# Two blocks of ScalarE's program change places in one sweep of a graph layer: the means of a pair of columns and the squares of the next product

## The chip, the core and the metric

The kernel runs on one core of one Trainium2 chip. The metric is the device time of one execution in microseconds (us). Five engines work side by side, each with its own list of instructions in a fixed order, and semaphores between them: TensorE (PE, matmuls and transposes), VectorE (DVE), ScalarE (ACT), GpSimd (POOL, which here issues indirect DMAs, that is gathers and scatters by a list of rows) and SyncE (SP, which here issues plain DMAs). ACT issues a few plain DMAs too.

## What is computed

Two layers of a graph network over 100,000 nodes with 256 features each, then a residual sum and a layer norm. The edge list holds 125,000 edges sorted by target; 100,000 of them are each node's edge to itself.

```python
def _sage_conv(x, src, dst, Wl, bl, Wr, num_nodes):
    agg = jax.ops.segment_sum(x[src], dst, num_segments=num_nodes)
    cnt = jax.ops.segment_sum(jnp.ones((src.shape[0],), x.dtype), dst, num_segments=num_nodes)
    mean = agg / jnp.maximum(cnt, 1.0)[:, None]
    out = mean @ Wl.T + bl + x @ Wr.T
    norm = jnp.linalg.norm(out, axis=-1, keepdims=True)
    return out / jnp.maximum(norm, EPS)
...
h = _sage_conv(x, src, dst, W1l, b1l, W1r, n)
h = jax.nn.relu(h)
h = _sage_conv(h, src, dst, W2l, b2l, W2r, n)
...
x = _layernorm(x + h, axis=-1)
```

## The kernel before

A node whose only edge is the one to itself needs no gather: its mean is its own row, so each layer is one product with Wl + Wr. The **sweep** (`dense_and_first`) treats all nodes that way. It goes through the nodes in 65 rounds of 3 slots of 512 rows; a round has six **steps** k = 0 to 5, each for 256 rows. In step k, PE makes the first-layer product of the next step (`layer_1`, into `ps_z1a` or `ps_z1b`), the second-layer product of this one (`layer_2`, into `ps_z2a` or `ps_z2b`), and at the end transposes the new `h_tile` into `ps_hT`. ACT copies `ps_hT` to `hT`, makes `h_tile` (relu with a scale), takes a root (`deviation`), and computes sums of squares of `ps_z1` (`squares_1`, L902 and the root L905) and of `ps_z2` (`squares_2`, L868 and L873). DVE turns the roots into scales, adds the residual and normalises the rows that are stored.

The nodes with other edges are done in 28 **blocks** of 8 **columns**, a column being 128 edges, one per partition. In rounds 11 to 39 the sweep carries one block per round beside the dense work (`with_columns`); the tables say in which step. For column pairs j = 0, 2, 4, 6:

```python
SUM = {0: (0, 1), 1: (2,), 2: (3,), 3: (4, 5), 4: (6,), 5: (7,)}
TURN = {1: 0, 3: 2, 4: 4, 6: 6}
MULTIPLY = {2: 0, 4: 2, 5: 4, 7: 6}
FINISH = {3: 0, 5: 2, 6: 4, 8: 6}
```

SUM is DVE's summing of gathered rows (`column_sum`). TURN is ACT's `mean` of two columns (L475), after it the two DMAs of `store_own` (L886), and PE's transposes of `mean` and `own` into `ps_colT` (L483, L485). MULTIPLY is ACT's copy of `ps_colT` to `colT` (L492), PE's products into `ps_col` (L501, L503), and ACT's squares of them (`norms`, L512 and L516). FINISH is DVE's `inverse_norms` (`col_rn`) and ACT's `finish` (L894), which writes `col_out`. Keys of 6 and more fall in steps 0, 1, 2 of the next round. So TURN stands in steps 0, 1, 3 and 4, and products of columns stand ahead of the transposes on PE only in steps 1 and 4; in steps 0 and 3 there are none.

Beside this a second loop turns once per block. POOL issues 32 indirect DMAs per block: 8 that gather records of edges (L761), then for each column a gather of `gathered` (L772), one of `own` (L774) and a scatter into a table, `redirect` (L776). At the end of step 2 DVE runs `records` (`block_end`, k == RECORDS), which reads the gathered records (L997 is its first instruction) and prepares the indices of the next block. It waits until every scatter of `redirect` has landed, since it overwrites their indices, and POOL waits for what it makes:

```python
dve.wait_ge(rec_got, 16 * CB * i + 16 * CB)
dve.wait_ge(r_put, 16 * CB * i)
```

SP's queue carries, for each slot, a refill of `xT_tile` (L711), the store of `h_tile` (L690), a refill of `x_tile` (L710) and the store of `o_tile` (L695), 512 KB each, and the stores of `col_out` (L704), 128 KB each.

After the sweep `second_layer` treats the 28 blocks again for layer 2. The order of everything is written out by hand; there is no scheduler.

Of the kernel before, what the change touches and what calls it, by code (L numbers as in the profile page):

```python
# [47 lines left out]
TURN = {1: 0, 3: 2, 4: 4, 6: 6}  # L48
# [318 lines left out]
def alone_wait(eng, sem, value, mark):  # L367


    eng.wait_ge(sem, value)  # L370
    eng.sem_inc(mark)  # L371
# [181 lines left out]
def dense_and_first(nc, stack, v, b):  # L553
# [10 lines left out]
    def pb(name):  # L564
# [32 lines left out]
    col = column_steps(  # L597
        nc, v, b, s, W["w1l_sb"], W["w1r_sb"], 0, one_bank=True)
# [13 lines left out]
    def loops(eng, step, finale=None, passes=None, between=None, block_end=None, alone=None):  # L612


        nb, n1, np = counts(eng)

        def with_passes(i, early):
            for k in range(PAIRS):
                step(i, k, early=early)
                if passes:  # L620
                    passes(i, k)

        with_passes(0, True)
        with eng.If(np > 1):
            with eng.Fori(0, np - 1) as i:
                with_passes(i + 1, False)
        for k in range(PAIRS):
            step(np, k)
            if between:
                between(k)  # L630
        def with_columns(i, now, before):

            for k in range(PAIRS):
                step(i, k, now, before)
                if block_end and now is not None:
                    block_end(k, now, nb)

        with_columns(np + 1, 0, None)
        with eng.If(n1 > 1):
            with eng.Fori(0, n1 - 1) as i:  # L640
                with_columns(np + 2 + i, i + 1, i)
        with_columns(np + 1 + n1, None, n1 - 1)
        with eng.Fori(np + 2 + n1, TRI) as i:
            for k in range(PAIRS):
                step(i, k)
        step(TRI, 0)
        if finale:
            finale()
        if alone:
            with eng.If(nb > n1):  # L650
                with eng.Fori(n1, nb) as i:
                    alone(i)
                    if block_end:
                        for k in range(PAIRS):
                            block_end(k, i, nb)
        return nb

    def beside(stage, k, now, before):

        found = []  # L660
        if now is not None and k in stage:
            found.append((now, stage[k]))
        if before is not None and k + PAIRS in stage:
            found.append((before, stage[k + PAIRS]))
        return found

    def delayed(eng, i, k, by, early, work):

        if k >= by or not early:
            work()  # L670

    def is_tail(i):
        return isinstance(i, int) and i == TRI

    with nc.Block() as block:
# [179 lines left out]
        @block.scalar  # L855
        def _(act):
            act.sem_inc(s["mean_made"], 2)
            act.sem_inc(s["drained"], 2)

            act.sem_inc(z2_rooted, 1)  # L860
            act.sem_inc(y_rooted, 3)

            def squares_2(i, k, par):

                u = PAIRS * i + k
                act.wait_ge(z2_made, u)
                for r in range(2):
                    last = se.activation(junk2[:, par, r, :], ps_z2[par][:, r, :], ACT.Square,  # L868
                                         accum_out=ss2[:, r:r + 1])
                last.then_inc(z2_squared, 1)  # L870
                act.wait_ge(z2_squared, u)
                act.wait_ge(z2_normed, u)
                se.activation(rt2[par][:], ss2[:], ACT.Sqrt).then_inc(z2_rooted, 1)  # L873

            def deviation(i, k, par):

                act.wait_ge(y_aggr, PAIRS * i + k)
                act.wait_ge(y_rstd, PAIRS * i + k)
                se.activation(rt3[:], mv[:, par, :, 1], ACT.Sqrt, bias=v["ln_eps"][:, 0:1]).then_inc(y_rooted, 1)

            def store_own(i, j, columns=2):

                for q in range(CB - 1 - j, CB - 1 - j - columns, -1):
                    rows = P * CB * i + P * (1 + q) if columns == 2 else 0
                    act.wait_ge(s["own"][q], 16 * i + 16)
                    act.dma_start(self_x[bass.ds(rows, P), :], b["own"][:, q, 0:D]).then_inc(own_stored[q], 16)  # L886

            def finish(i, j, columns=2):

                act.wait_ge(s["normed"], CB // 2 * i + j // 2 + 1)  # L890
                for n in range(columns):
                    q = CB - 1 - j - n
                    act.wait_ge(s["stored"][q], 16 * i)
                    se.activation(b["col_out"][:, q, :], b["ps_col"][n], ACT.Relu,  # L894
                                  scale=b["col_rn"][:, n:n + 1]).then_inc(s["drained"], 1)

            def squares_1(i, k):

                u = PAIRS * i + k
                act.wait_ge(z1_made, u + 1)  # L900
                for r in range(2):
                    last = se.activation(junk1[:, r, :], ps_z1[k % 2][:, r, :], ACT.Square, accum_out=ss1[:, r:r + 1])  # L902
                last.then_inc(z1_squared, 1)
                act.wait_ge(z1_squared, u + 1)
                se.activation(rt1[:], ss1[:], ACT.Sqrt).then_inc(z1_rooted, 1)  # L905

            def copy_hT(u):

                act.wait_ge(hT_made, u)
                se.copy(hT[:].rearrange("p r h c -> p (r h c)"), ps_hT[:].rearrange("p r c -> p (r c)")).then_inc(hT_copied, 1)  # L910

            def step(i, k, now=None, before=None, early=False):
                u = PAIRS * i + k
                delayed(act, i, k, 1, early, lambda: copy_hT(u))
                act.wait_ge(z1_normed, u + 1)
                if k % 2 == 0:
                    act.wait_ge(h_out[k // 2], 16 * i)
                for r in range(2):
                    last = se.activation(ht[k // 2][:, 2 * (k % 2) + r, :], ps_z1[k % 2][:, r, :], ACT.Relu,
                                         scale=rn1[:, r:r + 1])  # L920
                last.then_inc(h_made, 1)
                for block, j in beside(FINISH, k, now, before):
                    finish(block, j)
                delayed(act, i, k, 3, early, lambda: deviation(i, k, (k + 1) % 2))
                for block, j in beside(MULTIPLY, k, now, before):
                    col["copy_transposed"](act, block, j)
                    col["copy_transposed"](act, block, j + 1)
                if k < PAIRS - 1 and not is_tail(i):
                    squares_1(i, k + 1)
                elif k == PAIRS - 1:  # L930
                    squares_1(i + 1, 0)
                for block, j in beside(TURN, k, now, before):
                    col["mean"](act, block, j)
                    col["mean"](act, block, j + 1)
                    store_own(block, j)
                delayed(act, i, k, 1, early, lambda: squares_2(i, k, (k + 1) % 2))
                for block, j in beside(MULTIPLY, k, now, before):
                    col["norms"](act, block, j)

            def alone(i):  # L940
                for pair in range(0, CB, 2):
                    for j in (pair, pair + 1):
                        col["mean"](act, i, j)
                        col["copy_transposed"](act, i, j)
                    store_own(i, pair)
                    col["norms"](act, i, pair)
                    finish(i, pair)

            def finale():
                copy_hT(LASTU + 1)  # L950
                deviation(TRI, 1, 0)
                squares_2(TRI, 1, 0)
                deviation(TRI, 2, 1)
                deviation(TRI, 3, 0)

            squares_1(0, 0)
            nb = loops(act, step, finale, alone=alone)
            col["mean"](act, nb, 0)
            col["copy_transposed"](act, nb, 0)
            store_own(nb, 0, 1)  # L960
            col["norms"](act, nb, 0, 1)
            finish(nb, 0, 1)
            for q in range(CB):
                alone_wait(act, own_stored[q], 16 * nb + 16 * (q == CB - 1), v["mark"])
# [506 lines left out]
```

## Time and profile before

| | us |
|---|---|
| median of 3 runs | 3161.48 (3160.25 to 3169.12) |
| the profiled execution's own time | 3169.93 |
| its span | 3167.8 |
| sweep without columns and the preparation | 0 to 386 |
| sweep with columns | 386 to about 1762 |
| sweep without columns | about 1762 to 2430 |
| second layer | to the end |

Over the whole span PE is busy 89%, DVE 73%, ACT 69% and POOL 51%. A busy share is an average over these stages. What matters below is the sweep with columns, and there which wait ends last on each engine. In the lists of instructions in order of time, the first number is the start, the second the duration, both in us, and the brackets at a line's end hold the idle time of that engine just ahead of it and what ended it. A line with no brackets came right behind the one before it.

### The profile page before, as it was taken

What the parts mean: (1) busy time and instruction counts of PE and PEld (TensorE: products, weight loads), DVE (VectorE), ACT (ScalarE), POOL (GpSimd) and SP (SyncE); (2) the same over time, 40 slices, a digit from 0 to 9 for tenths busy, and PEclk for the clock granted to TensorE, in tenths of its full rate; (3) what the DMA queues carried; (4) which work ended last, traced back from release to release, by engine and by line L of the source; (5) the groups of instructions that cost most, each with busy time, mean ns of one, the idle gap of its engine ahead of it and who ended that gap; (6) DMA issues with size and microseconds to landing.
All of it is one profiled execution on the core that took longest, in us unless ns stands there. A gap on an engine that the chain in (4) does not pass through costs nothing. (4 is left out here: it accounts for less than half of the span.)

```text
span 3167.8 us, 66159 instructions
## 1 busy us (share of the span) xinstructions
PE 2809.5 (89%) x14271; PEld 2366.8 (75%) x14458; DVE 2326.0 (73%) x8913; ACT 2190.4 (69%) x8065; POOL 1618.8 (51%) x1765
## 2 busy tenths in 40 slices
PE   0999979999998999998999999999996878787886
PEld 0777768787887878787887888888885766666665
DVE  4899857676767767666767777777776777777775
ACT  0777757777777777776777777777775666666665
POOL 1000176666666666666666554451001677677665
PEclk9999989999999999999999999999998999999998
DMA  4566656776776766676775767767775445555553
GB/s 162 186 219 223 220 181 220 219 232 201 233 239 194 231 227 220 216 239 193 233 238 190 250 239 244 243 239 250 243 238 176 142 146 166 158 165 164 158 165 103
DMA packets 309503, 649.79 MB, mean 205 GB/s; under 512 B 63915, under 2 KB 180491, under 8 KB 308824
## 3 DMA queue, kind: packets, MB, share of 16 engines
q1 hardware_dynamic: 211056, 506.86, 47.1%
q0 software_dynamic: 64896, 111.94, 13.1%
q10 hardware_dynamic: 33512, 30.57, 2.9%
q8 instruction: 12, 0.20, 0.0%
q14 instruction: 27, 0.22, 0.0%
HBM read 354.98 MB, written 300.99 MB: 207 GB/s over the span
## 5 line engine op out<-in xcount | busy, mean ns | idle before, releaser
L761 POOL DMA_INDIRECT got<-edge_records,e_idx x232 | 223.5, 963 | 562.2 <-DVE e_idx L988 492.2
L483 PE MATMUL ps_colT<-ident,mean 128*128 128x128 f32 x900 | 193.5, 299 | 247.5 <-ACT mean L475 247.5
L816 PE MATMUL ps_z1b<-w1s_sb,xT_tile 128*128 128x256 f32 x1560 | 372.6, 382 | 4.6 <-issue 1.7
L816 PE MATMUL ps_z1a<-w1s_sb,xT_tile 128*128 128x256 f32 x1568 | 371.9, 380 | 1.6
L816 PE MATMUL ps_z2a<-w2s_sb,hT 128*128 128x256 f32 x1568 | 370.4, 379 | 3.1 <-issue 1.3
L816 PE MATMUL ps_z2b<-w2s_sb,hT 128*128 128x256 f32 x1560 | 368.5, 379 | 3.1 <-ACT hT L910 0.3
L483 PEld LDWEIGHTS ps_colT<-ident,mean 128*128 128x128 f32 x900 | 113.4, 149 | 315.3 <-ACT mean L475 307.4
L816 PEld LDWEIGHTS ps_z2a<-w2s_sb,hT 128*128 128x128 f32 x1568 | 298.2, 190 | 55.3
L816 PEld LDWEIGHTS ps_z2b<-w2s_sb,hT 128*128 128x128 f32 x1560 | 296.7, 190 | 55.1
L816 PEld LDWEIGHTS ps_z1b<-w1s_sb,xT_tile 128*128 128x128 f32 x1560 | 300.6, 193 | 39.5
L816 PEld LDWEIGHTS ps_z1a<-w1s_sb,xT_tile 128*128 128x128 f32 x1568 | 299.1, 191 | 38.1
L512 ACT ACTIVATE col_junk<-ps_col 128x256 bf16<-128x256 f32 x450 | 168.6, 380 | 223.8 <-PE ps_col L503 223.8
L425 DVE SCALAR_TENSOR_TENSOR acc<-acc,cur,gathered 128x257 f32<-128x257 f32 x448 | 215.0, 480 | 133.2 <-DMA gathered<-h_all,get_idx 123.1
L1055 DVE TENSOR_SCALAR o_tile<-o_tile,mv,rstd 128x256 f32<-128x256 f32 x782 | 295.7, 420 | 14.4
L1040 DVE BATCH_NORM_STATS2 stats<-o_tile 128x6 f32<-128x256 f32 x782 | 294.5, 419 | 13.5
L1348 ACT ACTIVATE col_out<-col_out,shift,rstd 128x256 f32<-128x256 f32 x225 | 122.9, 593 | 231.9 <-DVE shift L1413 231.2
L1243 POOL DMA_INDIRECT gathered<-h_all,get_idx x224 | 226.0, 1009 | 109.1 <-issue 80.3
L1249 POOL DMA_INDIRECT out<-col_out,put_idx x224 | 231.0, 1031 | 78.2 <-issue 69.7
L776 POOL DMA_INDIRECT redirect<-slot_i,put_i x224 | 231.6, 1034 | 68.3 <-issue 65.0
L792 POOL DMA_INDIRECT r_got<-redirect,r_idx x224 | 214.2, 956 | 89.5 <-issue 67.0
L772 POOL DMA_INDIRECT gathered<-x,src_i x224 | 220.0, 982 | 68.3 <-issue 67.1
L774 POOL DMA_INDIRECT own<-x,dst_i x224 | 216.1, 965 | 68.2 <-issue 65.5
(174 smaller groups left out, 7130.6 us busy)
## 6 DMA issues: line engine op xcount, KB each, us to landing
xT_tile<-xT SPq DMA_DIRECT2D x195, 512.0 KB, 5.4
x_tile<-x SPq DMA_DIRECT2D x195, 512.0 KB
h_all<-h_tile SPq DMA_DIRECT2D x195, 512.0 KB
out<-o_tile SPq DMA_DIRECT2D x195, 512.0 KB
self_x<-own ACTq DMA_DIRECT2D x225, 128.0 KB
h_all<-col_out SPq DMA_DIRECT2D x225, 128.0 KB
own<-h_all SPq DMA_DIRECT2D x225, 128.0 KB
x_own<-self_x SPq DMA_DIRECT2D x225, 128.0 KB
```

The source lines that it names most:

```text
L425: ve.scalar_tensor_tensor(b["acc"][par][:], b["acc"][1 - par][:], cur[:, 2, q:q + 1], b["gathered"][:, q, :], ALU.mult, ALU.add).then_inc( ...
L483: te.transpose(b["ps_colT"][buf][:, h, :], b["mean"][buf][:, h * P:(h + 1) * P], ident[:])
L761: nc.gpsimd.indirect_dma_start(got[:, q, :], None, v["recs"], bass.IndirectOffsetOnAxis(v["e_idx"][:, q:q + 1], 0)).then_inc(rec_got, 16)
L772: nc.gpsimd.indirect_dma_start(b["gathered"][:, q, 0:D], None, x, bass.IndirectOffsetOnAxis(v["src_i"][:, q:q + 1], 0)).then_inc(s["gather ...
L774: nc.gpsimd.indirect_dma_start(b["own"][:, q, 0:D], None, x, bass.IndirectOffsetOnAxis(v["dst_i"][:, q:q + 1], 0)).then_inc(s["own"][q], 16)
L776: nc.gpsimd.indirect_dma_start(v["redirect"], bass.IndirectOffsetOnAxis(v["put_i"][:, q:q + 1], 0), v["slot_i"][:, q:q + 1], None, bounds_ ...
L792: nc.gpsimd.indirect_dma_start(r_got[:, q:q + 1], None, v["redirect"], bass.IndirectOffsetOnAxis(r_idx[:, q:q + 1], 0)).then_inc(r_found, 16)
L816: last = te.matmul(z[:, r, :], aT[:, r, h, :], w[:, h, :], start=False, stop=(r == 1 and h == H - 1))
L1040: last = ve.bn_stats(stats[:, r, :], ot[t][:, j + r, :])
L1055: last = ve.tensor_scalar(ot[t][:, j + r, :], ot[t][:, j + r, :], mv[:, par, r, 0:1], rstd[:, r:r + 1], ALU.subtract, ALU.mult)
L1243: nc.gpsimd.indirect_dma_start(b["gathered"][:, q, 0:D], None, table, bass.IndirectOffsetOnAxis(get_idx[j // HB][:, q % HB:q % HB + 1], 0) ...
L1249: nc.gpsimd.indirect_dma_start(out, bass.IndirectOffsetOnAxis(put_idx[j // HB][:, q % HB:q % HB + 1], 0), b["col_out"][:, q, :], None, bou ...
```

## The change

In ACT's step, the loop over TURN (two means and the two DMAs of `store_own`) moves ahead of `squares_1`. No instruction is added or taken out. It concerns the four steps of each block that have a TURN entry, so 112 steps in all.

```diff
                 for block, j in beside(MULTIPLY, k, now, before):
                     col["copy_transposed"](act, block, j)
                     col["copy_transposed"](act, block, j + 1)
+                for block, j in beside(TURN, k, now, before):
+                    col["mean"](act, block, j)
+                    col["mean"](act, block, j + 1)
+                    store_own(block, j)
                 if k < PAIRS - 1 and not is_tail(i):
                     squares_1(i, k + 1)
                 elif k == PAIRS - 1:
                     squares_1(i + 1, 0)
-                for block, j in beside(TURN, k, now, before):
-                    col["mean"](act, block, j)
-                    col["mean"](act, block, j + 1)
-                    store_own(block, j)
                 delayed(act, i, k, 1, early, lambda: squares_2(i, k, (k + 1) % 2))
```

ACT in step 0 of the loop over blocks, before the change, from `finish` to the first mean (L902 and L905 are `squares_1`; ISA and REGISTER_ALU rows prepare the waits):

```order
241 L894 ACTIVATE col_out<-ps_col,col_rn 128x256 x2
242 L879 ACTIVATE rt<-mv,ln_eps 128x2
243 L900 REGISTER_ALU
244 L902 ACTIVATE junk,ss<-ps_z1b 128x256 x2
245 L905 ACTIVATE rt<-ss 128x2
246 L473 ISA
247 L474 REGISTER_ALU
248 L475 ACTIVATE mean<-sum,inv 128x256
```

The same place with the change:

```order
241 L894 ACTIVATE col_out<-ps_col,col_rn 128x256 x2
242 L879 ACTIVATE rt<-mv,ln_eps 128x2
243 L473 ISA
244 L474 REGISTER_ALU
245 L475 ACTIVATE mean<-sum,inv 128x256
246 L473 REGISTER_ALU
247 L474 REGISTER_ALU
248 L475 ACTIVATE mean<-sum,inv 128x256
```

The first mean now follows `deviation` (L879) directly, and `squares_1` stands behind both means and the two DMAs.

ACT in step 3 of the first round with columns (the step that follows `records`), as a difference, - before and + with the change:

```order
 L894 ACTIVATE col_out<-ps_col,col_rn 128x256 x2
 L879 ACTIVATE rt<-mv,ln_eps 128x2
-L900 REGISTER_ALU
-L902 ACTIVATE junk,ss<-ps_z1a 128x256 x2
-L905 ACTIVATE rt<-ss 128x2
 L475 ACTIVATE mean<-sum,inv 128x256 x2
 L886 DMA self_x<-own 128x256 x2
+L900 REGISTER_ALU
+L902 ACTIVATE junk,ss<-ps_z1a 128x256 x2
+L905 ACTIVATE rt<-ss 128x2
```

The squares and their root moved from ahead of the means to behind the DMAs. The lists of PE, DVE, POOL and SP are the same in both kernels.

## Rows read from the trace of the kernel before

**Rows 1.** Busy time by stretch; columns: length, PE, PEld, DVE, ACT, POOL, clock, DMA
```profile
458.00:1741.00 1283.00, 1211.06 (x6279) 1035.17 (x6387) 909.86 (x3626) 944.96 (x3466) 851.29 (x868) 0.99 0.69 221
```
**Rows 2.** Waits from 458 to 1741: total us, times, longest
```profile
POOL got L761 <- DVE e_idx L988: 158.9, 25, 8.3
...
PE ps_colT L483 <- ACT mean L475: 65.3, 55, 6.0
```
**Rows 3.** ACT in order of time, a step 0 and the step 1 behind it
```profile
1214.07 0.41 ACT L902 ACTIVATE junk<-ps_z1b 128x256 bf16<-128x256 f32 x1
...
1215.14 0.51 ACT L475 ACTIVATE mean<-sum,inv 128x256 f32<-128x256 f32 x1
...
1216.07 0.34 ACTq L886 DMA_DIRECT2D self_x<-own  x1
...
1217.44 0.57 ACT L910 COPY hT<-ps_hT 128x512 f32<-128x512 f32 x1
...
1220.84 0.91 ACT L475 ACTIVATE mean<-sum,inv 128x256 f32<-128x256 f32 x2
1221.26 2.08 ACTq L886 DMA_DIRECT2D self_x<-own  x2
```
**Rows 4.** PE in order of time, mean waits of steps 0 and 3
```profile
1192.71 0.44 PE L483 MATMUL ps_colT<-ident,mean 128*128 128x128 f32 x2 [0.47 <-ACT mean L475]
1215.70 0.44 PE L483 MATMUL ps_colT<-ident,mean 128*128 128x128 f32 x2 [0.70 <-ACT mean L475]
...
1219.01 0.38 PE L813 MATMUL ps_z2a<-bias,ones 128*128 128x512 bf16 x1
...
1239.03 0.44 PE L483 MATMUL ps_colT<-ident,mean 128*128 128x128 f32 x2 [1.05 <-ACT mean L475]
1288.13 0.49 PE L483 MATMUL ps_colT<-ident,mean 128*128 128x128 f32 x2 [3.83 <-ACT mean L475]
1312.80 0.44 PE L483 MATMUL ps_colT<-ident,mean 128*128 128x128 f32 x2 [0.70 <-ACT mean L475]
1429.89 0.44 PE L483 MATMUL ps_colT<-ident,mean 128*128 128x128 f32 x2 [3.33 <-ACT mean L475]
```
**Rows 5.** DVE in order of time, first instruction of records
```profile
475.52 0.17 DVE L997 COPY coming<-got 128x8 f32<-128x8 f32 x1
...
952.05 0.17 DVE L997 COPY coming<-got 128x8 f32<-128x8 f32 x1 [6.88 <-DMA redirect<-slot_i,put_i]
...
1233.98 0.17 DVE L997 COPY coming<-got 128x8 f32<-128x8 f32 x1 [1.88 <-DMA redirect<-slot_i,put_i]
1283.09 0.17 DVE L997 COPY coming<-got 128x8 f32<-128x8 f32 x1 [4.67 <-DMA redirect<-slot_i,put_i]
...
1424.84 0.17 DVE L997 COPY coming<-got 128x8 f32<-128x8 f32 x1 [4.17 <-DMA redirect<-slot_i,put_i]
1474.26 0.17 DVE L997 COPY coming<-got 128x8 f32<-128x8 f32 x1 [4.98 <-DMA redirect<-slot_i,put_i]
...
1710.28 0.17 DVE L997 COPY coming<-got 128x8 f32<-128x8 f32 x1
```
**Rows 6.** POOL in order of time, first and last issue of a block
```profile
946.24 1.01 POOL L776 DMA_INDIRECT redirect<-slot_i,put_i  x1 [0.30 <-issue]
...
1190.38 0.96 POOL L761 DMA_INDIRECT got<-edge_records,e_idx  x1 [5.77 <-DVE e_idx L988]
...
1230.15 1.01 POOL L776 DMA_INDIRECT redirect<-slot_i,put_i  x1 [0.30 <-issue]
1237.01 0.96 POOL L761 DMA_INDIRECT got<-edge_records,e_idx  x1 [5.84 <-DVE e_idx L988]
...
1277.04 1.27 POOL L776 DMA_INDIRECT redirect<-slot_i,put_i  x1 [0.30 <-issue]
```
**Rows 7.** SP in order of time, refill of xT_tile nearest to records
```profile
945.15 0.35 SPq L711 DMA_DIRECT2D xT_tile<-xT  x1
...
1232.12 0.35 SPq L711 DMA_DIRECT2D xT_tile<-xT  x1
...
1278.27 0.35 SPq L711 DMA_DIRECT2D xT_tile<-xT  x1
```

## The prediction

> **What bounds the kernel now.** Only rounds with columns change, so I read first the busy times by stretch [rows 1]. From 458 to 1741 us PE is busy 1211 of 1283 us (94%), POOL 851 (66%). By that view PE bounds the stage, and 72 us of it are idle. The waits [rows 2] say what the idle time is: 65.3 us of PE in 55 waits for ACT's mean. In the list of PE [rows 4] these waits stand in steps 0 (0.70 us nearly always) and 3 (0.47 at best, sometimes about 1, eight times 3.3 to 6.1). Steps 1 and 4 have column products ahead of the transposes and don't wait.
>
> The second view decides more. The same list of waits has POOL idle 158.9 us in 25 waits for DVE's indices [rows 2], once per block, and `records` waits for the last scatter of `redirect` [rows 5]. That is a loop of its own. Take the block from 1190.38: POOL issues until 1230.15 + 1.01 = 1231.16 (40.78 us), the scatter lands and `records` starts at 1233.98 (2.82 us), POOL starts again at 1237.01 (3.03 us) [rows 5, 6]. Sum: 46.63 us. The next turn: 1277.04 + 1.27 − 1237.01 = 41.30 us of issue, 4.78 us to landing (1283.09), 3.03 us: 49.11 us.
>
> PE's side of a block, mean wait to mean wait, is 1215.70 − 1192.71 = 22.99 us from step 3 to step 0, and 1239.03 − 1215.70 = 23.33 from step 0 to step 3, of which 1.05 − 0.47 is a longer wait [rows 4]. So with the shortest waits a block takes the **sweep** 22.99 + 22.75 = 45.74 us. POOL's loop takes 46.6. The sweep is already the faster one, and is held back: from 475.52 to 1710.28 there are 26 blocks of `records`, 47.49 us each [rows 5], above both figures. POOL's loop is what holds. In 21 of these 26, DVE waits for `redirect`; five have no wait, as 1710.28.
>
> Why 47.5 and not 46.6? Because some scatters land late. Let F be the moment at which DVE is free for `records`: 1233.98 − 1.88 = 1232.10 and 1283.09 − 4.67 = 1278.42 [rows 5]. SP issues the refill of `xT_tile`, with the store of `h_tile` right behind it (1 MB), at 1232.12 and 1278.27 [rows 7], so at F. POOL's last scatter ended its issue 0.94 us ahead of F in the first case and 0.11 us ahead of F in the second. Ahead of the burst a landing takes 2.8 us, with the burst it takes 4.8 (4.3 to 5.3 in eight such blocks). How long does this zone last? One row goes further in: the scatter of 946.24 + 1.01 = 947.25 ended 2.1 us behind its refill (945.15) and landed at 952.05, again 4.8 us [rows 5 to 7].
>
> The Trainium skill, "DMA: Bandwidth & Descriptors", section "Queues, rings and completion order", says that a DMA's semaphore increment is a strongly ordered write, which lands only after every earlier write from that DMA engine, across its queues. The trace agrees: 4.8 us in the burst, 2.8 ahead of it.
>
> **The change, part by part.** (1) *The means come earlier.* In step 0 the first mean starts at 1215.14; the squares ahead of it start at 1214.07 [rows 3]. So it moves 1.07 us forward, and so do the second mean and the DMAs, whose indices and sums are there (DVE made them in the step before). PE's wait of 0.70 us there goes, and in step 3 that of 0.47: PE's own work bounds then. The block of the sweep becomes 45.74 − 0.70 − 0.47 = **44.57 us**. In step 3, a wait longer than that shrinks by 1.07 us.
>
> (2) *squares_1 comes later*, by two means and the issue of two DMAs, 1216.07 + 0.34 − 1215.14 = 1.3 us at least, and 1221.26 + 2.08 − 1220.84 = 2.5 in a step 1, where the issues are slow [rows 3]. Who waits: DVE's `norm_1` for the root, and the column sums queued behind it. In step 0 DVE was at `norm_1` about 0.4 us after the old root, so it comes 0.9 us later. Its next deadline is `h_tile` of the next step, 2 us away, so I cost this at nothing; if that cover were gone, it is at most 0.9 us in each of 56 steps, 50 us, which I hold unlikely. ACT's total between `deviation` and the copy of `hT` is the same, so the copy still ends at 1217.44 + 0.57 = 1218.01. PE needs it at 1219.01 [rows 3, 4], and 0.70 earlier now: 1218.31, still behind the copy by 0.3 us.
>
> (3) *The DMAs of store_own* come 1.07 us earlier; POOL waits for them rarely and briefly. Nothing.
>
> If nothing else bounded, the sum of (1) would be 28 × 1.17 = 33 us for the short waits and about 8 × 1.07 + 8 × 0.5 = 13 us for the longer ones: 46 us.
>
> (4) *What is late next.* The sweep gets to `records` sooner; POOL's loop does not get shorter. Call w DVE's wait at `records`. In the trace PE's wait in step 3 is w − 0.84 (1.88 and 1.05; 4.67 and 3.83; 4.17 and 3.33) [rows 4, 5], with a floor of 0.47. With the change it is w − 0.84 − 1.07 = w − 1.91, floor 0. After such a wait of 3.8 us the granted clock falls to the lower level for some us: the next way to step 0 takes 1312.80 − 1288.13 = 24.67 instead of 22.99, so 1.68 us more; after 3.33 us of waiting it did not [rows 4].
>
> Follow one block to the next. POOL's last scatter ends its issue w + 3.03 + 41.30 = w + 44.33 after F; the next F comes P after F. Before: with w = 4.67, P = 45.74 + (3.83 − 0.47) + 1.68 = 50.8, so the scatter ends 4.67 + 44.33 − 50.8 = −1.8: ahead of the burst, short landing. This long wait resets the rhythm; then w grows by about 0.9 per block (short by 46.63 − 45.74) until the burst is hit again, every third or fourth block. And where the wait was 3.33 with no clock loss, the same sum gives 4.17 + 44.33 − 48.6 = −0.1: burst again, as seen (w = 4.98 in the next block, 1474.26) [rows 5]. The recurrence holds for both.
>
> With the change: from w = 0 the sweep gains 46.6 − 44.57 = 2.1 us per block, so one block later w is about 2 and after the next the scatter ends 2 + 44.0 − 44.7 = +1.3: inside the burst, landing 4.8, w = 6.1. PE waits 4.2, P = 44.57 + 4.2 + 1.6 = 50.4, the scatter ends at 6.1 + 44.33 − 50.4 = 0.0: burst, w = 4.8. PE waits 2.9, clock kept, P = 47.5, the scatter ends at +1.6: burst, w = 6.4. And so on: **there is no reset any more**, every scatter lands late. A block takes 3.03 + 41.30 + 4.8 = **49.1 us**, always. 26 blocks × 49.1 = 1276.6 us instead of 1234.8: +41.8. At the end, the last block's transposes start 1239.03 − 1233.98 − 1.07 = 3.98 us behind `records`, and not 1239.03 − 0.58 − 1232.10 = 6.35 as where DVE doesn't wait [rows 4, 5]; with the last wait of step 0 saved and a clock loss of 0 to 1.7: about −2.5. Sum: **+39 us**.
>
> The profiled execution took 3169.93 us, so 3209 by its own sum. The median is 8.4 us below; part of that may be fewer late landings, which don't matter to the new rhythm. Between 3200.5 and 3209 I take 3203.
>
> **Rivals.** *A mixed rhythm.* If a landing inside the burst takes less as the burst ends (3.5 us at +1.6 rather than 4.8), w settles at 5.1, PE waits 3.2, and a block takes 47.8: +8 − 2.5, some 3167. If the reset still comes every other block, a pair takes 46.6 + 49.1, again 47.8. Up to two thirds late gives 3180. For it: two late landings at +2 and −0.1 are all that span the zone. Time 3161 to 3186.
>
> *Faster, POOL at its short loop.* If landings at +1.2 are as short as ahead of the burst, w settles at 4.0, PE waits 2.1 each block, and a block takes 46.65: 26 × (47.49 − 46.65) = 22 us less, and 2.5 at the end, 3137; with some late ones 3150. Decides: landing time between 0 and +2 us. Against: the row with 4.8 at +2.1.
>
> *PE bounds.* PE's waits for means all shrink by what (1) gives, and POOL follows: 46 us less, 3115. It needs a POOL loop shorter than 44.6 us. POOL's 40.8 us of issue, with 0.3 us between one and the next [rows 6], speak against it: the sweep can't pull them. The Trainium skill, "Perfetto Trace Analysis", section "Identifying the Most-Contended Engine", takes the engine with the highest occupancy as the one to optimize first, which would be PE here.
>
> *The squares hurt.* A late `norm_1` delays `h_tile` and so the sweep. POOL's loop hides up to 2 us of it per block, and the rhythm moves back toward the old one: it would end among the mixed cases.
>
> **How the numbers follow.** All late, 3186 to 3214: 0.55. Mixed, 3161 to 3186: 0.24, of which 0.14 within 0.3% (about what a measurement of this kernel can tell from no change; to 3171). Short landings, 3137 to 3155: 0.14. PE bounds: 0.04. Above 3214: 0.03. A part of the short case (0.03) is within 0.3% too. So faster 0.16, same 0.17, slower 0.67; range 3147 to 3214, which leaves out the lower half of the short landings (0.07), PE bounds and what is above: 0.14.
>
> **What would show it.** In the profile after: PE's mean waits of step 0 gone; step 3's waits 2.5 to 4.5 in nearly each block, 65 us in total grown to over 80; DVE's wait for `redirect` at `records` 4.5 to 6.5 each time, total over 130; `records` 49 us apart; the refill of `xT_tile` ahead of the last scatter's end. Wrong if `records` come under 47 us apart, if landings inside the burst take 3 us, if a wait of step 0 stays, or if ACT's copy of `hT` becomes what PE waits for.

## The result and the profile after

The changed kernel takes 3201.27 us (3193.29 to 3212.69, four runs) against 3162.16 us before (3160.25 to 3169.12): a ratio of 1.0122, 95% interval 1.0087 to 1.0158. The change costs about 39 us. The profiled execution took 3212.69 us, its span 3210.6.

Busy time of the same stretch as in [rows 1], from the changed kernel, with the same columns:

```profile
458.00:1741.00 1283.00, 1186.24 (x6114) 1022.59 (x6220) 891.15 (x3530) 908.40 (x3375) 828.08 (x843) 0.97 0.68 216
```

Every engine got 2 to 4% less done in the same time, POOL too. The waits of the changed kernel from 458 to 1790 us, its rounds with columns (us in total, times, longest) answer to [rows 2]:

```profile
POOL got L761 <- DVE e_idx L988: 194.8, 25, 9.6
DVE coming L997 <- DMA redirect<-slot_i,put_i: 143.0, 27, 7.8
...
ACT col_out L894 <- DVE col_rn L408: 105.6, 25, 6.4
...
PE ps_colT L483 <- ACT mean L475: 94.6, 23, 5.9
```

PE waits for a mean 23 times instead of 55, and yet 94.6 us instead of 65.3. The two middle lines in the kernel before, from 458 to 1741 us:

```profile
DVE coming L997 <- DMA redirect<-slot_i,put_i: 57.9, 21, 6.9
ACT col_out L894 <- DVE col_rn L408: 31.7, 14, 5.5
```

DVE's wait for the scatter grew from 57.9 to 143.0 us. Taken in order, the waits of the changed kernel make a chain: the scatter lands late, DVE's `records` and behind them `inverse_norms` are late, ACT's `finish` waits for `col_rn`, and PE waits for the mean that follows.

What the change was made of, in the order of time. PE at a step 0 of the changed kernel, where [rows 4] had a wait of 0.70 us:

```profile
1042.62 1.89 PE L816 MATMUL ps_z2b<-w2s_sb,hT 128*128 128x256 f32 x8
1044.35 0.38 PE L483 MATMUL ps_colT<-ident,mean 128*128 128x128 f32 x2
1044.57 0.38 PE L485 MATMUL ps_colT<-ident,own 128*128 128x128 f32 x2
```

The wait is gone: the transposes follow the product directly. And PE at the next step 3, with what follows:

```profile
1072.19 0.69 PE L483 MATMUL ps_colT<-ident,mean 128*128 128x128 f32 x2 [5.61 <-ACT mean L475]
...
1073.95 1.06 PE L842 MATMUL ps_hT<-ident,h_tile 128*128 128x128 f32 x4
1075.09 1.89 PE L816 MATMUL ps_z1b<-w1s_sb,xT_tile 128*128 128x256 f32 x8
```

A wait of 5.61 us, and behind it two transposes at 0.69 us, where they take 0.44 behind a short wait [rows 4], and four at 1.06 instead of 0.60. From 1072 to 1076 us the granted clock averages 0.63 of 2.4 GHz: for most of that stretch it is at its lower level, 1.2 GHz.

DVE's first instruction of `records` in the changed kernel, the counterpart of [rows 5]:

```profile
479.88 0.17 DVE L997 COPY coming<-got 128x8 f32<-128x8 f32 x1 [3.35 <-DMA redirect<-slot_i,put_i]
529.82 0.17 DVE L997 COPY coming<-got 128x8 f32<-128x8 f32 x1 [7.44 <-DMA redirect<-slot_i,put_i]
575.86 0.17 DVE L997 COPY coming<-got 128x8 f32<-128x8 f32 x1 [1.01 <-DMA redirect<-slot_i,put_i]
...
1018.21 0.17 DVE L997 COPY coming<-got 128x8 f32<-128x8 f32 x1 [5.37 <-DMA redirect<-slot_i,put_i]
1068.16 0.17 DVE L997 COPY coming<-got 128x8 f32<-128x8 f32 x1 [7.47 <-DMA redirect<-slot_i,put_i]
1117.34 0.17 DVE L997 COPY coming<-got 128x8 f32<-128x8 f32 x1 [5.36 <-DMA redirect<-slot_i,put_i]
...
1751.82 0.17 DVE L997 COPY coming<-got 128x8 f32<-128x8 f32 x1 [7.33 <-DMA redirect<-slot_i,put_i]
```

From 479.88 to 1751.82 there are 26 blocks, (1751.82 − 479.88) / 26 = 48.92 us each, against 47.49 before. POOL and SP at two of these blocks, the last scatter, and the refill of `xT_tile` (L711) with the store of `h_tile` (L690) behind it:

```profile
1012.00 1.25 POOL L776 DMA_INDIRECT redirect<-slot_i,put_i  x1 [0.30 <-issue]
1021.22 0.96 POOL L761 DMA_INDIRECT got<-edge_records,e_idx  x1 [7.98 <-DVE e_idx L988]
...
1060.84 1.00 POOL L776 DMA_INDIRECT redirect<-slot_i,put_i  x1 [0.30 <-issue]
```
```profile
1012.80 0.35 SPq L711 DMA_DIRECT2D xT_tile<-xT  x1
1013.34 0.33 SPq L690 DMA_DIRECT2D h_all<-h_tile  x1
...
1060.47 0.35 SPq L711 DMA_DIRECT2D xT_tile<-xT  x1
1061.01 0.33 SPq L690 DMA_DIRECT2D h_all<-h_tile  x1
```

In the first, the scatter's issue ends at 1013.25, 0.45 us behind the refill, and it lands at 1018.21, 4.96 us later. In the second it ends at 1061.84, 1.4 us behind, and lands 6.32 us later. In the first only the refill stands ahead of the end of the scatter's issue, and the store of `h_tile` comes 0.09 us behind it; in the second the store is 0.83 us ahead as well. POOL's loop in the second: 3.01 us of turning (from `records` to its next issue), 40.62 of issue, 6.32 of landing.

### The profile page after: what moved, and what is told of

Read it like the earlier page. It is cut to its first block and busy times, and to the rows that moved or that the text cites. A ratio compares the mean times of both kernels' runs of the same rounds, so it can differ in the third digit from the quotient of the medians.

```text
span 3210.6 us, 66159 instructions
## 1 busy us (share of the span) xinstructions
PE 2823.8 (88%) x14271; PEld 2387.2 (74%) x14458; DVE 2330.6 (73%) x8913; ACT 2177.2 (68%) x8065; POOL 1617.4 (50%) x1765
## 5 line engine op out<-in xcount | busy, mean ns | idle before, releaser
L816 PE MATMUL ps_z1b<-w1s_sb,xT_tile 128*128 128x256 f32 x1560 | 379.9, 388 | 5.8 <-issue 3.3
L842 PE MATMUL ps_hT<-ident,h_tile 128*128 128x128 f32 x1564 | 244.5, 280 | 6.7 <-ACT h_tile L919 5.6
```

The lines of the kernel that those rows point to most:

```text
L816: last = te.matmul(z[:, r, :], aT[:, r, h, :], w[:, h, :], start=False, stop=(r == 1 and h == H - 1))
L842: last = te.transpose(ps_hT[:, r, h * P:(h + 1) * P], ht[k // 2][:, 2 * (k % 2) + r, h * P:(h + 1) * P], ident[:])
```

## The experiments

Two theories stand against each other. L: POOL's loop with late landings holds the sweep, as in the prediction. S: the later squares themselves slow the sweep. The table has all kernels; "apart" is the mean distance of the last 26 `records` in the profiled execution, "landing" the mean from the end of the last scatter's issue to `records`, "late" how many of the 26 are over 3.6 us. In e4 and e5 DVE doesn't wait, so there is no landing to read.

| kernel | median us | ratio to before (95%) | apart | landing | late |
|---|---|---|---|---|---|
| before | 3162 | | 47.49 | 3.36 | 8 |
| after | 3201.3 | 1.0122 (1.0087 to 1.0158) | 48.92 | 4.92 | 21 |
| e1, steps 0 and 3 | 3201.3 | 1.0125 (1.0108 to 1.0141) | 48.66 | 4.59 | 19 |
| e2, steps 1 and 4 | 3161.2 | 0.9999 (0.9989 to 1.0009) | 47.21 | 3.20 | 9 |
| e4, after, no scatter | 3073.9 | 0.9717 (0.9701 to 0.9733) | 44.13 | | |
| e5, before, no scatter | 3117.6 | 0.9859 (0.9843 to 0.9875) | 45.73 | | |
| e6, after, records in step 3 | 3155.1 | 0.9983 (0.9974 to 0.9993) | 47.26 | 3.03 | 3 |
| e7, before, records in step 3 | 3164.6 | 1.0016 (1.0006 to 1.0026) | 47.52 | 3.42 | 10 |
| e8, after, late refill | 3121.2 | 0.9883 (0.9867 to 0.9900) | 45.72 | 1.95 | 0 |
| e10, before, late refill | 3146.8 | 0.9947 (0.9930 to 0.9964) | 46.62 | 2.54 | 0 |
| e9, means alone | 3180.4 | 1.0071 (1.0049 to 1.0093) | 47.97 | 3.76 | 14 |
| e11, step 3 alone | 3182.2 | 1.0050 (1.0032 to 1.0069) | 47.96 | 3.93 | 15 |
| e12, step 0 alone | 3172.0 | 1.0020 (1.0006 to 1.0033) | 47.74 | 3.58 | 15 |
| e13, e8 with early keys | 3102.9 | 0.9803 (0.9784 to 0.9822) | 45.04 | 1.77 | 0 |

The kernels did not all run on one chip, and the kernel before had medians from 3159.3 to 3163.8 us on them. The ratios are taken against runs of the kernel before on the same chip, so they decide where medians are close.

**Which of the four steps costs.** In e1 the moved block stands ahead of the squares for k in (0, 3) and behind them otherwise; e2 has (1, 4):

```diff
+                if k in (0, 3):
+                    for block, j in beside(TURN, k, now, before):
+                        col["mean"](act, block, j)
+                        col["mean"](act, block, j + 1)
+                        store_own(block, j)
                 if k < PAIRS - 1 and not is_tail(i):
                     squares_1(i, k + 1)
...
+                if k not in (0, 3):
                     for block, j in beside(TURN, k, now, before):
```

> The change in steps 0 and 3 alone; in steps 1 and 4 the old order. Theory L (POOL's loop with late landings of the redirect scatter): only in steps 0 and 3 does PE wait for a mean, so all of the loss is here: 3190 to 3210 us, records about 49 us apart. Rival S (the later squares_1 and with it norm_1 and the column sums slow the sweep): 56 of the 112 steps are changed, so about half of the 39 us, near 3180.

> The change in steps 1 and 4 alone, where column products cover the means. Theory L: PE never waited there, so 3162 us within 5, records 47.5 us apart. Rival S: the squares are late here too, by up to 2.5 us where the DMA issues are slow, so half of the loss or more, 3180 or above.

e1 has the whole loss, e2 none of it, to a tenth of a percent either way. The squares are late in both. Where PE didn't wait for a mean, the order of means and squares is free, and S falls for steps 1 and 4. For steps 0 and 3, where means and squares move together, it takes the next pair.

**POOL's loop taken out.**

```diff
-                    nc.gpsimd.indirect_dma_start(v["redirect"], bass.IndirectOffsetOnAxis(v["put_i"][:, q:q + 1], 0),
-                                                 v["slot_i"][:, q:q + 1], None,
-                                                 bounds_check=N - 1, oob_is_err=False).then_inc(r_put, 16)
...
-            alone_wait(pool, r_put, 16 * CB * nb, v["mark"])
...
-                dve.wait_ge(r_put, 16 * CB * i)
```

> The changed kernel without the scatter into redirect and without the waits for it (8 of POOL's 32 issues per block are left out; the second layer then reads other rows). Theory L: POOL's loop is about 10 us shorter and can't hold the sweep, so a block takes 44.6 us and the time is 26 x (47.49 - 44.57) = 76 us under the kernel before, near 3085, and 30 us under the same with the old order. Rival S: slower than the same with the old order, by up to 39 us.

> The kernel before without the scatter into redirect and without the waits for it. Theory L: a block takes the sweep's own 45.7 us, so 26 x (47.49 - 45.74) = 45 us less than before, near 3117; PE's wait for a mean is 0.70 in each step 0 and 0.47 in each step 3. Rival S says nothing against that for this kernel, only for its pair.

The sign turns. Without the scatter the new order is 3117.6 − 3073.9 = 43.7 us faster; with it, 39 slower. The squares are as late in e4 as in the changed kernel, so S falls for steps 0 and 3 too. e5 came out at 3117.6, as worked out, at 45.73 us per block. e4 was faster than worked out: 44.13, not 44.57. The busy times from 458 to 1700 us, of e5 and then of e4, show what the new order does to PE:

```profile
458.00:1700.00 1242.00, 1210.93 (x6412) 1030.13 (x6411) 909.31 (x3626) 943.14 (x3476) 622.64 (x656) 1.00 0.69 228
```
```profile
458.00:1700.00 1242.00, 1242.00 (x6632) 1071.39 (x6631) 942.41 (x3759) 964.22 (x3622) 647.73 (x682) 1.00 0.73 237
```

1242.00 of 1242 us: PE never stops. e5's waits for the mean say where the other 0.43 us per block were:

```profile
PEld ps_colT L483 <- ACT mean L475: 52.7, 54, 1.1
PE ps_colT L483 <- ACT mean L475: 31.1, 54, 0.7
```

PE's matmuls idle 31.1 / 27 = 1.15 us per block, but its weight loads 52.7 / 27 = 1.95. What a block lost to the two waits, 45.73 − 44.13 = 1.60 us, lies between the two. The load that stands ahead of a stalled transpose is late as well; that this makes up the difference is a reading of these rows, and no run shows it apart.

**The burst taken away from the landing.** With the late refill SP waits for the slot's residual ahead of the refill of `xT_tile` and the store of `h_tile`, so both come behind `records`:

```diff
+                if refill:
+                    alone_wait(sp, y_made, PAIRS * i + 2 * t + 4, v["mark"])
                 if refill_T:
                     sp.wait_ge(z1_made, PAIRS * i + 2 * t + 2)
                     refill_T()
                 sp.wait_ge(h_made, PAIRS * i + 2 * t + 2)
                 sp.dma_start(view_h, ht[t][part]).then_inc(h_out[t], 16)
                 if refill:
-                    sp.wait_ge(y_made, PAIRS * i + 2 * t + 4)
                     refill()
```

> The changed kernel with SP's refill of xT_tile and store of h_tile held until the residual of the slot (y_made) is done, so behind records instead of beside the scatter's landing. Theory L: landings of 2.8 us or less, a block of 46.6 us, near 3137 us. Rival N: landings of 5 to 6 us stay, near 3200. If the late transfers make PE or ACT wait for them, the time is above 3137 for that reason, and their waits show it.

> The kernel before with SP's refill of xT_tile and store of h_tile held until y_made. With the changed kernel the same edit gave 3121 us, landings of 1.8 to 2.2 us and 45.7 us per block. Theory L: here the sweep's own 45.74 us and POOL's loop of about 45.7 nearly meet, some jitter of both on top, 46 us per block: 3122 to 3135 us, so that the change neither costs nor gives more than 10 us once the landing is short. Rival S (the change costs time in itself): this is under 3100 us, some 40 below the changed kernel with the same edit.

e8 is 80 us below the changed kernel by the medians, 76 by the ratios, from this edit on SP alone, with ACT's order unchanged. The edit concerns SP in the rounds without columns too, but by the profiled executions 26 × (48.92 − 45.72) = 83 of 91 us lie in the 26 blocks. Its last scatter, SP's transfers around it, and `records`, from three lists of e8 (the added line shifts the numbers by one):

```profile
1161.05 1.00 POOL L777 DMA_INDIRECT redirect<-slot_i,put_i  x1 [0.30 <-issue]
```
```profile
1158.43 0.33 SPq L696 DMA_DIRECT2D out<-o_tile  x1
1159.02 1.08 SPq L705 DMA_DIRECT2D h_all<-col_out  x2
1167.93 0.35 SPq L712 DMA_DIRECT2D xT_tile<-xT  x1
```
```profile
1163.90 0.17 DVE L998 COPY coming<-got 128x8 f32<-128x8 f32 x1 [2.98 <-DMA redirect<-slot_i,put_i]
```

Issue ends at 1162.05, it lands 1.85 us later, and the refill comes 4 us behind that. The issue ends 1.14 us behind F, where landings of the changed kernel took 5.2 to 6.6 us. No landing of e8 is late. e10 was expected at 3122 to 3135 and took 3146.8: its landings are 2.5 us, not 2, so POOL's loop is 46.6, and DVE still waits about 2.1 us in each block. In both kernels the loop holds. In the new order the scatter's issue mostly ends 1.1 us behind the moment F, in the old one 0.4 ahead of it, nearer to the stores of `o_tile` and `col_out`: SP issued `o_tile` 3.4 to 3.6 us ahead of that end in most blocks of e8, 1.8 to 2.1 in most of e10. So with short landings the change gives 3146.8 − 3121.2 = 25.6 us by the medians, and 0.64%, some 20 us, by the ratios, since e8 and e10 ran on different chips. The expectation of under 10 was wrong. Of the 0.90 us per block between the two, 0.59 are the landing and 0.31 POOL's issue, 40.98 us against 40.67. That the nearer stores make the landing longer is read from their distance, no run moves them; why POOL's issue is longer stays open.

**records elsewhere.** RECORDS = 3 instead of 2.

> The changed kernel with DVE's records at the end of step 3, not of step 2, so that the scatter's landing falls between two bursts of SP's transfers (the DMA engines are nearly idle about 10 us behind the refill in the trace before). Theory L: landings of 1.5 to 2.8 us, a POOL loop of 45.3 to 46.6 us, so 3110 to 3137 us. Rival N (the landing is long for another reason than the burst, such as POOL's own queue): landings stay at 5 to 6 us and the time near 3200.

> The kernel before with records at the end of step 3. Theory L: the sweep's 45.74 us and a loop of 45.3 to 46.6 us nearly meet; 46 us per block, 3120 to 3137 us, hardly slower than the changed kernel with the same shift. Rival N: 3162, as before.

Both theories missed. The landings are no longer 5 to 6 us, which speaks against N, but 3.0 and 3.4 on average, not 1.5 to 2.8, and the loop stays at 47.3 to 47.5 us. No transfer of SP stands near the scatter there. What does are ACT's two stores of `self_x`, 128 KB each, which in e6 come within 1.7 us of the end of its issue in all 26 blocks. That they are what keeps the landing at 3 us, above the 1.9 of e8, is not shown by a run. The loss of the new order is gone (e6 against e7 is 9.5 us faster), and so is most of the gain expected of the shift.

**The DMAs left behind the squares.** In e9 only the means move:

```diff
+                for block, j in beside(TURN, k, now, before):
+                    col["mean"](act, block, j)
+                    col["mean"](act, block, j + 1)
                 if k < PAIRS - 1 and not is_tail(i):
                     squares_1(i, k + 1)
...
                 for block, j in beside(TURN, k, now, before):
-                    col["mean"](act, block, j)
-                    col["mean"](act, block, j + 1)
                     store_own(block, j)
```

> Only the two means go ahead of squares_1; the two DMAs of store_own stay behind it, as before (the label says step 3, the edit is this one in all four steps). Theory L: PE's waits shrink as in the changed kernel, so its time, 3190 to 3212 us. Rival D (the DMAs ahead of the squares cause the loss, by their issue time on ACT or by other timing of their transfers): 3162 or below.

Half of the loss, between the two. ACT at a step 3 of e9 shows why:

```profile
1488.59 0.20 ACT L905 ACTIVATE rt<-ss 128x2 f32<-128x2 f32 x1
1488.73 0.85 ACTq L886 DMA_DIRECT2D self_x<-own  x2
1489.63 0.38 ACT L868 ACTIVATE junk<-ps_z2a 128x256 bf16<-128x256 f32 x1 [0.84 <-issue]
```

Behind a short root the two issues stop ACT for 0.84 to 1.0 us in steps 0 and 3. In the kernel before, where they come behind the second mean, 0.24 to 0.26 us of it are left in a step 3 and 0.40 to 0.45 in a step 0 (one step 3 has 0.34); in the changed kernel, where the squares follow, nothing. So ACT's step is some 0.9 us longer than in the changed kernel, and PE now waits for the copy of `hT`. From 458 to 1700 us it does so 26 times on `ps_z2a` and 17 times on `ps_z2b`:

```profile
PEld ps_z2a L813 <- ACT hT L910: 17.5, 26, 0.7
PEld ps_z2b L813 <- ACT hT L910: 9.7, 17, 0.7
```

So the sweep is a little slower than in the changed kernel, the scatter is ahead of it more often, and 14 landings are late instead of 21. A slower sweep would make the faster kernel here. That reading is worked out from these rows; no run separates it from a direct effect of the later `self_x` transfers.

**Step 3 and step 0 apart.** As e1, with (3,) and (0,):

> The change in step 3 alone. The sweep's block is 45.74 - 0.47 = 45.27 us and PE's long waits shrink by 1.07, so the pause that put the sweep behind the scatter is smaller. Worked by the recurrence with landings of 4.8 at the burst's start and 5.8 behind it: w runs 1.8, 5.3, 6.5, 1.8, records 48.5 us apart, near 3185 us. Rival S: a quarter of the loss, near 3172.

> The change in step 0 alone. The sweep's block is 45.74 - 0.70 = 45.04 us, PE's waits in step 3 are as before, so a long one still resets the rhythm, only sooner: w alternates between 1.3 and 4.7, records 47.9 us apart, near 3171 us. Rival: the gain of 0.70 per block arrives, 28 x 0.70 = 20 us, 3140 us.

Both near their expectation: 3182 for 3185, 3172 for 3171. The gain of 0.70 us per block in step 0 doesn't arrive; it costs. In e12 w alternates, mostly between 1.0 and about 5, as the recurrence has it. In e11 records are 47.96 us apart, not 48.5: short landings come a little more often than the recurrence had them.

**A kernel that beats both.** To e8, e13 adds another order of DVE's work at `records`: `ahead` makes `e_f` and `e_idx` of `keys(i + 2)`, the indices of POOL's next record gathers, ahead of the wait for the scatter; `valid` is still made behind `records`.

```diff
                 dve.wait_ge(rec_got, 16 * CB * i + 16 * CB)
+                if ahead:
+                    ahead()
                 dve.wait_ge(r_put, 16 * CB * i)
```

> The changed kernel with the late refill, and with DVE making the next record indices (e_idx) ahead of its wait for the scatter, so that POOL starts about 0.5 us sooner after each landing. Theory L: POOL's loop is what holds in that kernel, so each of 26 blocks takes 0.5 us less, about 3108 us. If POOL's loop doesn't hold there, 3121 us stays.

3102.9 us, 18 us under e8 by the medians, for 26 × (45.72 − 45.04) = 17.7; by the ratios, which allow for the two chips, it is 25. From `records` to POOL's next issue it is 2.39 us instead of 3.02. Those 0.63 us, taken out of the way from DVE to POOL, come back in full in every block; this is the plainest sign that POOL's loop holds. The kernel is 2.0% faster than the one before, 3.1% faster than the changed one.

## Why the prediction was right, and where it was not

The forecast was 3203 us, from a sum of +39, for an all-late rhythm; measured were 3201.3 and +39. The sum was made for the profiled execution, and there the agreement is looser: 42.8 us, of which 37.2 in the 26 blocks (41.8 forecast), 4.4 ahead of them, where the forecast had nothing, and 1.3 behind them, where it had −2.5. Point by point:

*The bound.* Right. POOL's loop, not PE, holds the rounds with columns: e4, e5 and e13.

*The means come earlier.* PE's waits of step 0 are gone, and PE's wait in step 3 is 5.61 for w = 7.47, so w − 1.86, where w − 1.91 was worked out. The size of the saving was too small: 1.17 us per block by PE's matmul waits, 1.60 by e4 and e5. The row of the weight loads had it.

*The squares and the DMAs cost nothing.* Right by e2 for steps 1 and 4, and by e4, where PE never stops, for all four. PE doesn't wait for `hT` in the changed kernel.

*The landing in the burst.* Wrong in size and shape. It was taken as 4.8 us throughout. In the changed kernel it is 4.4 to 5.0 us where the issue ends 0.4 us behind F, and at 1.14 to 1.16 behind F it is 5.2 once and 6.1 to 6.6 in the ten other blocks. In those ten SP has issued the store of `h_tile` 0.8 us ahead of that end, in the one with 5.2 us 0.5 ahead; where the landing is 4.4 to 5.0 the store comes just behind. Further in it shortens again: 4.8 us at 2.46 behind F. In e1 the place of 1.14 to 1.16 gave anything from 4.9 to 6.6, so the distance alone doesn't fix it.

*There is no reset any more, every scatter lands late.* This is the step that failed. Five of the 26 landed early: 575.86 with a wait of 1.01 us is one. A longer landing makes a longer wait of PE, w up to 7.8, and behind it, with the clock down, the sweep falls so far back that the next scatter can be ahead of the burst again. PE at a step 3 and the step 0 behind it, twice in the changed kernel, and the `records` that follow the second:

```profile
1415.82 0.44 PE L483 MATMUL ps_colT<-ident,mean 128*128 128x128 f32 x2 [1.57 <-ACT mean L475]
...
1437.94 0.38 PE L483 MATMUL ps_colT<-ident,mean 128*128 128x128 f32 x2
...
1466.09 0.69 PE L483 MATMUL ps_colT<-ident,mean 128*128 128x128 f32 x2 [5.91 <-ACT mean L475]
...
1490.54 0.38 PE L483 MATMUL ps_colT<-ident,mean 128*128 128x128 f32 x2
```
```profile
1508.76 0.17 DVE L997 COPY coming<-got 128x8 f32<-128x8 f32 x1 [1.87 <-DMA redirect<-slot_i,put_i]
```

The first way takes 22.12 us at a mean granted clock of 1.00, the second 24.45 at 0.90. Behind waits of 4.5 to 5.9 us this way took 23.4 to 24.7 us, so 1.3 to 2.5 more, where the forecast had 1.6 once and then none; the five early landings follow ways of 24.0 to 24.7. The 21 late landings average 5.45 us, the five early ones 2.69, together 4.92 where 4.8 always was forecast; POOL's issue takes 40.9 us on average, not 41.3. So 48.92 us per block came out near the 49.1. These errors nearly cancel, and in so far the sum is right by luck.

*Clock.* The row of before had no fall after 3.33 us of waiting. PE of the changed kernel after two waits of 3.5 us:

```profile
1022.23 0.44 PE L483 MATMUL ps_colT<-ident,mean 128*128 128x128 f32 x2 [3.51 <-ACT mean L475]
...
1023.81 1.89 PE L816 MATMUL ps_z1b<-w1s_sb,xT_tile 128*128 128x256 f32 x8
...
1121.36 0.44 PE L483 MATMUL ps_colT<-ident,mean 128*128 128x128 f32 x2 [3.50 <-ACT mean L475]
...
1123.14 3.38 PE L816 MATMUL ps_z1b<-w1s_sb,xT_tile 128*128 128x256 f32 x8 [0.22 <-issue]
```

The same product took 1.89 us behind the first and 3.38 at the lower level behind the second. So the length of the wait alone doesn't tell, and the extra of 1.68 us in the forecast was one value of several.

*The signs.* PE's waits of 94.6 us in total and DVE's of 143.0 are as named (over 80, over 130). Each one spreads wider than named: DVE's from 1.0 to 7.8 us where 4.5 to 6.5 was, PE's in step 3 from nothing to 5.9 where 2.5 to 4.5 was. In the chances a hundredth is misplaced: the cases as listed add up to 0.15 for faster and 0.68 for slower.

*Rivals.* The mixed rhythm (some 3180) is what e9 and e11 show; the changed kernel is nearer to all-late. Short landings give 3121 us in e8, even less than the 3137 worked out, since with the burst away they take 1.9 us, not 2.8. PE as the bound is e4, and it needed POOL's loop cut by eight issues. The Trainium skill, "DMA: Bandwidth & Descriptors", section "Queues, rings and completion order", says that a semaphore's increment lands behind earlier writes of its DMA engine, across queues. e8 agrees: landings fall from 4.92 to 1.95 us when 1 MB of SP's transfers moves away. No run separates that order from the scatter simply sharing the DMA engines with those transfers.

## What to carry to other kernels

Two loops that turn once per round meet at one wait. Look at the period of each, not at busy shares: here PE was 94% busy and not the bound. A faster sweep arrived earlier at the wait and put its own transfers in front of the transfer it waits for. If a fence is waited for in every round, ask which transfers are issued in the 3 us around it, and move those first; after that the reordering that had cost 1.2% gave 0.6 to 0.8%.

## What the runs showed of the hardware

- The landing of a scatter of 128 rows of 4 bytes took 1.7 to 2.3 us in 24 of 26 blocks of e8 (1.4 and 2.5 in the others), with 0.8 MB issued by SP up to 4 us ahead of it and nothing of SP's beside it; in the changed kernel it took 2.4 to 3.0 us ahead of the burst, 4.4 to 5.0 with its issue ending 0.4 us behind F, and 6.1 to 6.6 in ten of eleven blocks with its issue ending 1.15 us behind F. There, being late by 0.7 us more cost 1.1 to 2.2 us more of landing in those ten.
- Two plain DMAs issued by ACT right behind a 0.2 us instruction stopped ACT for 0.84 to 1.0 us in steps 0 and 3 of e9. Behind the mean (0.5 us) they left 0.24 to 0.45 us in the kernel before, and no idle time in the changed one.
- Behind waits of PE of 4.5 to 5.9 us the way from step 3 to step 0 of the changed kernel took 1.3 to 2.5 us more than the 22.12 us it takes at full granted clock; behind waits of 2.9 to 3.5 us it took 1.7 more in two cases and none in three.
